# Adaptive-norm block on one core: suffix totals and FFN shift on GpSimd, a ring of three batches, x in halves, FFN residual added by VectorE

**Profile.** How to read it: one execution, slowest core, us unless ns; L and a number is a source line. 1 busy time by engine, 2 the same in 40 slices (tenths; PEclk the granted TensorE clock), 3 DMA queues, 4 the chain that set the end, 5 groups by cost and what they waited for, 6 DMA issues and landing times.

```text
span 236.0 us, 3611 instructions
## 1 busy us (share of the span) xinstructions
PE 198.1 (84%) x1028; PEld 146.2 (62%) x1028; DVE 180.8 (77%) x442; ACT 148.1 (63%) x330; POOL 136.4 (58%) x153
## 2 busy tenths in 40 slices
PE   0898199998999899697499999999988868569984
PEld 0543195455966587355368887876786647357873
DVE  2549945989687787988979999898998989547730
ACT  2278737799999978655885757445537535543442
POOL 6301137608793595988484797865575395475240
PEclk9999779999999999999979999999999999958999
DMA  6590000000000000000000000010001000000011
GB/s 194 123 249 1 0 0 4 0 0 0 4 1 0 0 1 3 0 0 0 1 0 3 22 22 4 0 46 0 3 22 46 3 22 22 22 3 21 26 44 44
DMA packets 11340, 5.66 MB, mean 24 GB/s; under 512 B 1653, under 2 KB 11193, under 8 KB 11321
## 3 DMA queue, kind: packets, MB, share of 16 engines
q1 hardware_dynamic: 11008, 5.31, 8.2%
q10 hardware_dynamic: 312, 0.13, 0.2%
HBM read 3.34 MB, written 2.10 MB: 23 GB/s over the span
## 4 chain that ended last, share of the span: by engine, by line
PE 24%; issue 10%; DVE 9%; POOL 8%; ACT 3%; POOLq 1%; DVEq 0%; ACTq 0%
PE pv L1098 5%; POOL q_o L450 5%; PE pa L1096 5%; PE pv L1060 3%; DVE q_x L909 2%; POOL q_r L438 2%; DVE q_am L893 2%; PE pa L1087 2%; PE pa L1119 2%; PE pg L1045 2%; PE pa L1107 2%; DVE q_r L912 1%; PE pv L1079 1%; ACT q_A L639 1%; PE pa L1069 1%
## 5 line engine op out<-in xcount | busy, mean ns | idle before, releaser
L450 POOL TENSOR_TENSOR q_o<-q_r,q_sp 128x960 f32<-128x960 f32 (+2 forms) x18 | 30.6, 1698 | 20.3 <-DVE q_r L912 15.4
L438 POOL TENSOR_TENSOR q_r<-q_x,q_rs 128x960 f32<-128x960 f32 (+2 forms) x18 | 29.7, 1652 | 15.3 <-DVE q_rs L901 15.3
L1022 PE MATMUL pa<-wcat,hT 128*128 128x496 f32 x64 | 29.6, 587 | 0.6 <-ACT hqT L645 0.5
L1096 PE MATMUL pa<-guT,hqT 128*128 128x352 f32 x64 | 26.0, 490 | 1.2 <-ACT hqT L645 1.1
L1119 PE MATMUL pa<-wdg,fqT 128*128 128x128 f32 x192 | 26.7, 275 | 0.0
L654 ACT ACTIVATE sgl<-pa 128x352 f32<-128x352 f32 x32 | 14.6, 463 | 18.4 <-PE pa L1096 16.1
L909 DVE SCALAR_TENSOR_TENSOR q_x<-q_A,q_r 128x960 f32<-128x960 f32 (+2 forms) x18 | 18.7, 1037 | 9.2 <-ACT q_A L639 9.0
L1098 PE MATMUL pv<-guT,hqT 128*128 128x352 f32 x64 | 25.1, 475 | 0.4 <-DVE oc L850 0.3
L1119 PEld LDWEIGHTS pa<-wdg,fqT 128*128 128x128 f32 x192 | 24.0, 192 | 0.0
L923 DVE TENSOR_TENSOR q_x<-sgl,pv 128x352 f32<-128x352 f32 x32 | 15.9, 516 | 7.2 <-PE pv L1098 6.1
L406 POOL TENSOR_TENSOR vs<-kvg,cw 128x256 f32<-128x256 f32 x32 | 19.2, 627 | 2.6 <-DVE cw L808 2.6
(11 more groups left out here) (144 smaller groups left out, 477.0 us busy)
## 6 DMA issues: line engine op xcount, KB each, us to landing
x_all<-in_L_attn_x_dram SPq DMA_DIRECT2D x4, 512.0 KB, 6.4
out_dram<-x_all SPq DMA_DIRECT2D x16, 128.0 KB, 1.8
wmod_sb<-in_L_wmod_dram SPq DMA_DIRECT2D x1, 384.0 KB, 4.5
wraw<-in_L_ffn_w_down_dram SPq DMA_DIRECT2D x1, 176.0 KB, 4.4
wraw<-in_L_ffn_w_gate_dram SPq DMA_DIRECT2D x1, 128.0 KB, 3.4
wraw<-in_L_ffn_w_up_dram SPq DMA_DIRECT2D x1, 128.0 KB, 3.0
wcat<-in_L_attn_Wq_dram ACTq DMA_DIRECT2D x1, 64.0 KB, 3.5
wcat<-in_L_attn_Wk_dram ACTq DMA_DIRECT2D x1, 64.0 KB, 4.4
```

Of the source, the lines that this page charges most:

```text
L438: g.tensor_tensor(blocks(q_r[:, s % 2, c]), blocks(q_x[:, s % 2, c]), spread(q_rs[:, s % 2, n]), ALU.mult)\
L450: g.tensor_tensor(blocks(q_o[:, s % 2, c]), blocks(q_r[:, s % 2, c]), spread(q_sp[:, s % 2, n]), ALU.mult)\
L1022: te.matmul(bank_a(("PP%d" % k, i))[:, 0:NCAT], hT[:, b, 2 * j + k, :], wcat[:, :], start=True, stop=True).then_inc(S["a_full"], 1)
L1096: te.matmul(bank_a(("G%d" % k, i))[:, 0:I], lhs, guT[:, 0, :], start=True, stop=True)\
```

**Timings so far.**

- median of 3 runs: 239.03 us (237.57 to 239.46)
- the profiled execution: 237.73 us, its span 236.0 us
- TensorE matmuls busy: 198.1 us (84%), 1028 instructions
- VectorE busy: 180.8 us (77%), 442
- ScalarE busy: 148.1 us (63%), 330
- GpSimd busy: 136.4 us (58%), 153
- mean granted TensorE clock: 0.964

**Task.**

```python
h = layernorm(x) * (1 + ca) + sa                 # sa, ca, ga, sb, cb, gb: from silu(c) @ wmod, per batch
q, k = l2norm(h @ Wq), l2norm(h @ Wk); v = h @ Wv          # 16 heads of 8
beta, fast, slow = sigmoid(h @ Wb), sigmoid(h @ Wfd + bfd), sigmoid(h @ Wsd + bsd)
flux = clip(sigmoid(silu((k * beta) @ Wtf1 + btf1) @ Wtf2 + btf2), 0.01, 0.99)
for a in (fast, slow):
    cs = cumsum(log(a + 1e-6), tokens)
    w = exp(cs[last] - cs)                       # exp of the sum of all later logs
    M_a = einsum(k * beta * w, v * beta) / (w.sum(tokens) + 1e-6)      # 8 x 8 per head
    o_a = q @ M_a
x = x + ga * ((alpha * o_fast + (1 - alpha) * o_slow) @ Wo)            # alpha = 0.5 + 0.3 flux
h = layernorm(x) * (1 + cb) + sb
hq = fp4(h)                                      # per block of 16: max, scale, round, scale back
g = silu(hq @ fp4(w_gate).T) * (hq @ fp4(w_up).T)          # 352 wide
x = x + gb * (fp4(g) @ fp4(w_down).T)
```

**Patch.** Seven things change. kvg has room for three batches (KRING 3). The suffix sums over a batch's 8 tiles are made on GpSimd by three shifted additions, and TensorE then needs two products where it had eight. The totals of the decays come from one product 256 columns wide and a reduction on VectorE, where there were eight products of 32 columns. The shift after the second norm (+ sb) is added by GpSimd right behind its multiplication, not by VectorE. F4 has no product of x with the identity; its result goes to a VectorE bank and VectorE adds it to x, and ScalarE has no F4. The x of batch 0 is loaded in two halves, and that of batch 1 ahead of the small weights. The variance gets its epsilon from a reduction over two columns, one of which holds 1e-5. All four lists of ORDER are new.

```diff
-    KRING = 2
+    KRING = 3
...
-        mv = sb("mv", [P, NB, T, 2])
+        mv = sb("mv", [P, NB, T, 3])
...
-                   "F3": ["FT0", "FT1"], "F4": ["Y2"]}
-        fills_v = {"O1": ["PO"], "O3": ["Y"], "F1": ["U0", "U1"]}
+                   "F3": ["FT0", "FT1"]}
+        fills_v = {"O1": ["PO"], "O3": ["Y"], "F1": ["U0", "U1"], "F4": ["Y2"]}
...
-            sp.dma_start(x_all[:, 0], x_v[0]).then_inc(S["x0"], 16)
+            for k in range(2):
+                sp.dma_start(x_all[:, 0, 4 * k:4 * k + 4], x_v[0][:, 4 * k:4 * k + 4]).then_inc(S["x0" if k == 0 else "x0b"], 16)
...
+            sp.dma_start(x_all[:, 1], x_v[1]).then_inc(S["x1"], 16)
...
-                sp.wait_ge(S["a_free"], slot_a[("Y2", i)] + 1)
+                sp.wait_ge(S["v_free"], slot_v[("Y2", i)] + 1)
...
 @block.gpsimd
+            def GC(b):
+
+                pool.wait_ge(S["lf"], b + 1)
+                for k, d in enumerate((1, 2, 4)):
+                    if k:
+                        pool.wait_ge(S["sfx"], 3 * b + k)
+                    g.tensor_tensor(lf[:, 0:T - d, :], lf[:, 0:T - d, :], lf[:, d:T, :], ALU.add).then_inc(S["sfx"], 1)
...
             def O3(i):
                 pool.wait_ge(S["veb"], i + 1)
+                if i >= 2:
+                    pool.wait_ge(S["xn2"], 2 * i - 2)
...
             def L1(i):
...
                                 ALU.mult).then_inc(S["u"], 1)
+                pool.wait_ge(S["u"], i + 1)
+                h2 = q_x[:, (i + Q_NORM) % 2, QF0:QCOLS].rearrange("p (t d) -> p t d", t=2)
+                g.tensor_tensor(h2, h2, mb[:, b, 1, :].unsqueeze(1).to_broadcast([P, 2, D]), ALU.add).then_inc(S["h2"], 1)
...
 @block.scalar
-            def F4(i):
-
-                b, j = divmod(i, NP_)
-                t = bank(("Y2", i))
-                a.activation(x_all[:, b, 2 * j:2 * j + 2, :], t[:, 0:2 * D].rearrange("p (t d) -> p t d", t=2),
-                             ACT.Copy).then_inc(S["a_free"], 1)
...
 @block.vector
-                v.tensor_scalar(ve[:, r, :], mv[:, r, :, 1], 1e-5, None, ALU.add).then_inc(S["ve"], 1)
+                v.tensor_reduce(ve[:, r, :], mv[:, r, :, 1:3], axis=AX.X, op=ALU.add).then_inc(S["ve"], 1)
...
             def GF(b):
                 t = gate_bank(("TOT", b))
-                v.tensor_scalar(rt1[:, :], t[:, 0:2 * H], 1e-6, 1.0 / FLUX_GAIN, ALU.add, ALU.mult).then_inc(S["g_free"], 1)
+                v.tensor_reduce(ws[:, :], t[:, 0:T * 2 * H].rearrange("p (t c) -> p c t", t=T), axis=AX.X, op=ALU.add)\
+                    .then_inc(S["g_free"], 1)
                 dve.wait_ge(S["g_free"], slot_g[("TOT", b)] + 1)
+                v.tensor_scalar(rt1[:, :], ws[:, :], 1e-6, 1.0 / FLUX_GAIN, ALU.add, ALU.mult).then_inc(S["rt1"], 1)
...
-                v.tensor_scalar(veb[:, r, :], mvb[:, r, :, 1], 1e-5, None, ALU.add).then_inc(S["veb"], 1)
+                v.tensor_reduce(veb[:, r, :], mvb[:, r, :, 1:3], axis=AX.X, op=ALU.add).then_inc(S["veb"], 1)
...
                 if s - Q_NORM < PAIRS:
-                    h2 = q_x[:, r, QF0:QCOLS].rearrange("p (t d) -> p t d", t=2)
-                    dve.wait_ge(S["u"], s - Q_NORM + 1)
-                    v.tensor_tensor(h2, h2, mb[:, (s - Q_NORM) // NP_, 1, :].unsqueeze(1).to_broadcast([P, 2, D]),
-                                    ALU.add).then_inc(S["h2"], 1)
                     dve.wait_ge(S["h2"], s - Q_NORM + 1)
...
+            def F4(i):
+                b, j = divmod(i, NP_)
+                t = bank(("Y2", i))
+                xr = x_all[:, b, 2 * j:2 * j + 2, :]
+                v.tensor_tensor(xr, xr, t[:, 0:2 * D].rearrange("p (t d) -> p t d", t=2), ALU.add).then_inc(S["v_free"], 1)
...
 @block.tensor
             def GC(b):
-                pe.wait_ge(S["lf"], b + 1)
+                pe.wait_ge(S["sfx"], 3 * b + 3)
                 t = bank_g(("TRI", b))[:, 0:T * 2 * H].rearrange("p (t c) -> p t c", t=T)
                 te.matmul(t, tri[:, :], lf[:, :, :], start=True, stop=False)
-                for d in range(1, T):
-                    last = te.matmul(t[:, 0:T - d, :], ones[:, :], lf[:, d:T, :], start=False, stop=(d == T - 1))
-                last.then_inc(S["g_full"], 1)
+                te.matmul(t[:, 0:T - 1, :], trile[:, :], lf[:, 1:T, :], start=False, stop=True).then_inc(S["g_full"], 1)
 
             def GE(b):
                 g_done(("TRI", b))
-                t = bank_g(("TOT", b))[:, 0:2 * H]
-                for n in range(T):
-                    last = te.matmul(t, ones[:, :], wexp[:, n, :], start=(n == 0), stop=(n == T - 1))
-                last.then_inc(S["g_full"], 1)
+                te.matmul(bank_g(("TOT", b))[:, 0:T * 2 * H], ones[:, :], wexp[:, :, :].rearrange("p t c -> p (t c)"),
+                          start=True, stop=True).then_inc(S["g_full"], 1)
...
             def F4(i):
                 b, j = divmod(i, NP_)
-                t = bank_a(("Y2", i))
-                v_done(("Y", i))
+                t = bank_v(("Y2", i))
                 a_done(("FT1", i))
                 pe.wait_ge(S["wdg"], b + 1)
                 for k in range(2):
-                    te.matmul(t[:, k * D:(k + 1) * D], ident[:, :], x_all[:, b, 2 * j + k, :], start=True, stop=False)
                     for ch in range(3):
                         last = te.matmul(t[:, k * D:(k + 1) * D], fqT[:, (2 * i + k) % 4, ch * P:(ch + 1) * P],
-                                         wdg[:, b % 2, ch, :], start=False, stop=(ch == 2))
-                last.then_inc(S["a_full"], 1)
+                                         wdg[:, b % 2, ch, :], start=(ch == 0), stop=(ch == 2))
+                last.then_inc(S["v_full"], 1)
```

More of the change, by code:

```diff
@@ L59 @@
     "gpsimd": """
[L60 to L64, removed]
@@ L65 @@
-        O3:15 QO:17 QR:18 L1:15 QO:18 QR:19 GH:3 QO:19 QR:20 QO:20 QR:21 QO:21""",
-    "scalar": """
[L67 to L76, removed]
@@ L77 @@
-    "vector": """
[L78 to L86, removed]
@@ L87 @@
-    "tensor": """
[L88 to L97, removed]
+        P0:0 P0:1 P0:2 P0:3 GC:0 GB:0 GE:0 V0:0 V1:0 V2:0 GO:0 V3:0 GF:0 GC:1 GB:1 W2:0 GE:1 V0:1 O3:0 GO:1 V1:1
@@ new lines @@
+        V2:1 V3:1 L1:0 GF:1 O3:1 QR:4 GC:2 L1:1 O3:2 GB:2 W3:0 L1:2 O3:3 QR:5 QO:4 GE:2 V0:2 V1:2 O3:4 GO:2 QO:5
+        L1:3 QR:6 V2:2 V3:2 GF:2 QO:6 GB:3 QR:7 O3:5 GC:3 L1:4 QO:7 GH:0 QR:8 O3:6 L1:5 GE:3 QO:8 L1:6 QR:9 V0:3
+        V1:3 V2:3 QO:9 O3:7 QR:10 L1:7 V3:3 GF:3 QO:10 O3:8 QR:11 O3:9 L1:8 QO:11 QR:12 GH:1 L1:9 O3:10 QO:12
+        GO:3 QR:13 O3:11 L1:10 QO:13 O3:12 L1:11 QR:14 O3:13 QR:15 QO:14 L1:12 QO:15 O3:14 GH:2 L1:13 QR:16
+        O3:15 QR:17 QO:16 L1:14 QO:17 L1:15 GH:3 QR:18 QR:19 QO:18 QO:19 QR:20 QR:21 QO:20 QO:21""",
@@ new lines @@
+    "scalar": """
+        setup:0 MB:0 KW:0 PX:0 PX:1 PX:2 PP:0 PX:3 PP:1 PX:4 PP:2 PX:5 PP:3 PX:6 PP:4 GA:0 XN:8 PX:7 XN:9 PP:5
+        PX:8 XN:10 PP:6 GD:0 GS:0 PX:9 PP:7 PP:8 W1:0 GE:0 PX:10 PP:9 XN:11 GA:1 PP:10 GG:0 PX:11 XN:12 XN:13
+        GD:1 GS:1 PX:12 O2:0 XN:14 PP:11 GE:1 PX:13 XN:15 PX:14 PP:12 O2:1 L1:0 PP:13 GA:2 O2:2 L1:1 PP:14 O2:3
+        QA:4 PX:15 W3:0 L1:2 GG:1 GD:2 GS:2 QA:5 PP:15 O2:4 O2:5 N4:0 F1:0 L1:3 GA:3 QA:6 N4:1 F1:1 L1:4 N4:2
+        F1:2 QA:7 L1:5 O2:6 F3:0 GD:3 GS:3 N4:3 GE:2 QA:8 GG:2 O2:7 F1:3 L1:6 N4:4 F3:1 QA:9 F1:4 GE:3 O2:8 F3:2
+        N4:5 L1:7 QA:10 O2:9 F1:5 N4:6 O2:10 L1:8 F1:6 QA:11 F3:3 GG:3 N4:7 L1:9 O2:11 QA:12 F3:4 F1:7 N4:8
+        O2:12 F1:8 QA:13 L1:10 L1:11 F3:5 O2:13 N4:9 F1:9 L1:12 QA:14 O2:14 F3:6 QA:15 F3:7 N4:10 L1:13 F1:10
+        O2:15 N4:11 F1:11 QA:16 F3:8 QA:17 L1:14 F3:9 N4:12 L1:15 F1:12 N4:13 F1:13 QA:18 F3:10 QA:19 F3:11
+        N4:14 F1:14 N4:15 F1:15 QA:20 F3:12 QA:21 F3:13 F3:14 F3:15""",
@@ new lines @@
+    "vector": """
+        P0:0 MV:0 XN:0 XN:1 P0:1 XN:2 XN:3 XN:4 XN:5 PP:0 P0:2 XN:6 PP:1 PP:2 P0:3 PP:3 GA:0 XN:7 PP:4 GB:0 W0:0
+        GK:0 PP:5 W1:0 PP:6 GE:0 GA:1 PP:7 GF:0 W2:0 GB:1 PP:8 GG:0 GK:1 GY:0 O1:0 PP:9 PP:10 O1:1 GE:1 O3:0
+        GA:2 GF:1 L1:0 PP:11 O1:2 PP:12 O3:1 GB:2 Q:4 O1:3 L1:1 GK:2 PP:13 O3:2 GY:1 GG:1 PP:14 L1:2 QT:4 O3:3
+        Q:5 O1:4 O1:5 L1:3 QT:5 GE:2 GA:3 O3:4 PP:15 F1:0 Q:6 GB:3 GF:2 GK:3 QT:6 L1:4 F1:1 Q:7 O1:6 O3:5 F1:2
+        L1:5 QT:7 GG:2 Q:8 O3:6 O1:7 GY:2 QT:8 L1:6 F1:3 Q:9 GE:3 O1:8 GF:3 O3:7 F4:0 QT:9 F1:4 Q:10 L1:7 O1:9
+        O3:8 O1:10 QT:10 F1:5 Q:11 L1:8 GG:3 O3:9 GY:3 F1:6 QT:11 L1:9 O1:11 Q:12 F4:1 O1:12 O3:10 F4:2 QT:12
+        L1:10 F1:7 Q:13 O3:11 O1:13 F1:8 L1:11 QT:13 O3:12 F4:3 O1:14 Q:14 O3:13 F1:9 L1:12 Q:15 F4:4 QT:14
+        L1:13 F4:5 O3:14 QT:15 O1:15 F1:10 Q:16 O3:15 F1:11 Q:17 QT:16 L1:14 F4:6 F4:7 QT:17 L1:15 F4:8 F1:12
+        Q:18 F1:13 Q:19 QT:18 QT:19 F4:9 F1:14 Q:20 F1:15 Q:21 QT:20 F4:10 F4:11 QT:21 F4:12 F4:13 F4:14 F4:15""",
@@ new lines @@
+    "tensor": """
+        setup:0 MB:0 KW:0 PX:0 PX:1 PX:2 PP:0 PX:3 PP:1 PX:4 PP:2 PX:5 PP:3 PX:6 PP:4 PX:7 PP:5 PX:8 PP:6 PX:9
+        GC:0 PP:7 PP:8 GE:0 PX:10 PP:9 PP:10 V0:0 V1:0 V2:0 V3:0 GG:0 PX:11 O1:0 GC:1 O1:1 GE:1 PX:12 O2:0 PP:11
```

(66 more changed lines are left out.)

**Forecast.** TensorE was taken to hold the pace at about 40 to 80 and 120 to 180 us, 100 of 236 us. 239 less 10 plus 3 gave 232 us, expected between 226 and 239.

**Outcome.** Faster: a run takes 4.4% less time than it did.

| | before | changed |
|---|---|---|
| median | 238.30 us (4 runs, 237.40 to 239.46) | 228.09 us (4 runs, 226.12 to 228.68) |
| ratio, 95% interval | | 0.9555 (0.9477 to 0.9632) |
| the profiled execution, its span | 237.73, 236.0 us | 227.87, 226.1 us |

What follows compares the result with a forecast made beforehand.

Steps and rivals of the forecast that it cites:

- TensorE loses 17.6 us, and half of it reaches the end: Down projection, suffix sums and totals: 17.6 us less TensorE work, of which 8 to 9 us should reach the end.
- the full slices of the kernel before: TensorE busy 19.5 of 20 us from 60 to 80 us, and 19.1 (VectorE 18.3) from 160 to 180 us.
- VectorE gives shift additions away, takes residual additions, and gains nothing: VectorE: 16 shift additions go, 16 residual additions of 0.40 us and about 1 us of wider reductions come; no gain.
- The ring of three and x in halves bring 1 to 2 us by work moved ahead: Projection work moves ahead into TensorE's 5.6 idle us from 20 to 40 us; 1 to 2 us more saved.
- GpSimd's slower additions and the suffix additions cost 3 us: Tail additions 0.34 us slower per pair, three dependent additions ahead of each batch's suffix product; about 3 us in all.
- 18 forecast: GpSimd gains 16 times 0.74 us and some 6 us of suffix additions, 18 us on 136.
- The rising side: GpSimd's added work holds VectorE back, to 243 us: GpSimd's 18 us delay VectorE where it has 2 us slack in 20; 243 us; slower by over 1% given 0.15.

**Why the time came out near the forecast, though several of its terms did not.**

The main cause: the kernel gains 10.2 us (238.3 to 228.1 us, ratio 0.9555) because lighter work on TensorE and on VectorE meets four lists of steps (ORDER, with the ring of three batches) that fit this work. Under the new lists each relief counts, and they add up: with TensorE's removed products put back as products of zeros the kernel took 235.97 us (7.9 more), with the shift back on VectorE 235.51 (7.4 more), with both 244.46 (16.4 more), and with the epsilon added by a plain VectorE addition 231.36 (3.3 more). Under the old lists, TensorE lightened nearly as much brought 236.30 us beside 238.74, and with the shift on GpSimd too 237.88 beside 239.17. In the last of these VectorE was busy only 2.5 us less, so what the old lists would make of a VectorE that is really lighter stays open. All new operations set into the old lists took 256.02 us, part of it a wait of 12.3 us for suffix additions that were placed badly there. The new lists with the old operations took 250.70 us, so they are no gain by themselves.

**TensorE loses 17.6 us, and half of it reaches the end.** Its busy time fell by 13.9 us, and putting the products back raised it by 15.0 and the time by 7.9 us; 8 to 9 were forecast. The size of the gain was right, but the reason holds only under the new lists: the prediction read the full slices of the kernel before as a bound on it, and there TensorE busy for 11 us less saved 2.4 us. In that run the stretch from the quantizer's first step to its last stayed at 152.5 us, and TensorE waited 16.6 us for the quantizer's last product where it had waited 14.9. Of the 8.7 us by which the products put back lengthened the profiled execution, 4.5 came ahead of the quantizer's first step, a stretch in which the changed kernel is no faster than the one before. A static list gives time back only where its next step is ready. The Trainium skill, Perfetto Trace Analysis, section Per-engine timelines (its part Tensor Engine Instruction), says that VectorE, ScalarE and GpSimd run strictly in order, with limited reordering on TensorE for weight loads alone. The traces agree so far as they can: TensorE stood idle over the transposes while later products were in its list. In the old lists this wait was 14.9 us, 16.6 with TensorE lighter and 21.0 with the shift on GpSimd as well; in the new ones it was 5.1 us.

**VectorE gives shift additions away, takes residual additions, and gains nothing.** This is the step that failed. The prediction offset the 16 shift additions against 16 residual additions of 0.40 us, by their sizes, and did not read the shift's own row in the kernel before:

```profile
L890 DVE TENSOR_TENSOR q_x<-q_x,mb 128x256 f32<-128x256 f32 x16 | 7.5, 468 | 0.9 <-POOL q_x L428 0.7
```

The two do not cost the same. The residual addition reads x and a PSUM bank and took 0.36 to 0.42 us wherever it stood. The shift reads two tensors in SBUF; back on VectorE under the new lists it took 0.88 us on average, 14.1 us in all, because it was held while GpSimd's two-input pass ran, to 1.93 us in one case where 0.42 is its own time. Moving it took 8.7 us net off VectorE there (192.2 to 183.5), since others of its small operations took longer without it, and the kernel gained 7.4. The second miss is the epsilon, which the prediction left out: the 16 plain additions behind the second norm took 5.9 us before and 8.4 us in the new lists, the reductions 2.5. Running the plain addition again cost 3.3 us. The Trainium skill, SBUF — State Buffer, section Who interferes with whom, says that a VectorE instruction with two SBUF inputs contends with a GpSimd instruction that reads SBUF, that in a two-port mode, which tensor_scalar can enter, whoever comes first blocks the other for its whole instruction, and that tensor_reduce on this chip never contends. The traces agree: 0.16 us for every one of the 16 reductions, 0.17 to 1.10 us for the same additions.

**The ring of three and x in halves bring 1 to 2 us by work moved ahead.** They did not show as a shorter beginning: the first quantizer step begins at 69.9 us and began at 69.6. VectorE and ScalarE did 4.1 and 6.6 us more of their work ahead of it, which leaves less for the steps, where the whole 10.3 us were saved. What the ring is worth apart from the lists was not run; the new lists cannot run with a ring of two, since they project batch 2 ahead of the states of batch 0.

**GpSimd's slower additions and the suffix additions cost 3 us.** No such cost shows. GpSimd's busy time rose by 21.0 us (18 forecast) and the shift took 0.73 us there, 0.26 more than before on VectorE. The Trainium skill, GPSIMD Engine Reference, section Engine selection, calls such two-input work about twice as slow there; here it is 0.73 against 0.42 us when VectorE is not held, and less than VectorE's 0.88 when it is. The time behind the last quantizer step stayed at 13.7 us (13.6 before). For the 12 suffix additions TensorE waited once, 2.8 us, where it had waited 7.7 us for ScalarE's logarithms ahead of the same product before.

**The rising side: GpSimd's added work holds VectorE back, to 243 us.** The time did not come: between the first and the last quantizer step VectorE was busy for 87% (85% before). But the holding is real. In the old lists, with TensorE lighter and the shift on GpSimd, VectorE's scale of the quantizer took 9.3 us where it had taken 5.2, and the kernel took 237.88 us beside 236.30 without that move.

So 232 us was 3.9 us too slow, and part of the nearness is luck: VectorE's relief was put at nothing, 3 us were set against the change that do not show as a cost, and the forecast had no term for the new lists, without which the lighter TensorE was worth 2.4 us and not 8 to 9.
